# Expert blocks begun inside the last attention step with four tables, and the last norm in eight groups

**Profile.** One profiled execution on the slowest core, in us unless ns is written; L12 is line 12 of the kernel. 1 busy time (PEld: TensorE's weight loads), 2 busy tenths in 40 slices (PEclk: granted clock), 3 DMA queues, 4 the chain that ended last, 5 costly groups with the idle time before them and its releaser, 6 DMA issues.

```text
span 461.0 us, 10470 instructions
## 1 busy us (share of the span) xinstructions
PE 400.1 (87%) x3147; PEld 289.1 (63%) x3147; DVE 311.4 (68%) x831; ACT 303.9 (66%) x682; POOL 267.1 (58%) x425
## 2 busy tenths in 40 slices
PE   2489999899999999999999879984998999999550
PEld 1256677566666667666767545652796899999420
DVE  2666777677777877778778676877666655554354
ACT  4545877777887878878778645782566566666222
POOL 8745453656577896497785335757174634343343
PEclk9997999999999999999999968996798999999966
DMA  4388655974627622313313300013021221111143
GB/s 120 101 228 244 230 173 147 250 229 154 190 79 179 194 82 51 115 46 70 102 61 70 102 15 32 25 43 75 19 61 51 65 60 42 45 51 37 33 161 91
DMA packets 40810, 47.54 MB, mean 103 GB/s; under 512 B 5923, under 2 KB 33954, under 8 KB 40754
## 3 DMA queue, kind: packets, MB, share of 16 engines
q1 hardware_dynamic: 38452, 42.64, 32.9%
q0 software_dynamic: 2304, 4.24, 2.8%
HBM read 24.10 MB, written 23.22 MB: 103 GB/s over the span
## 4 chain that ended last, share of the span: by engine, by line
PE 56%; POOL 15%; DVE 13%; issue 6%; DMA 4%; SPq 4%; ACT 2%; POOLq 0%; ACTq 0%; DVEq 0%
PE bank L586 10%; PE bank L550 9%; PE bank L608 8%; PE bank L456 4%; PE bank L486 4%; DVE negmax L1162 4%; PE bank L491 3%; PE bank L470 3%; PE bank L528 3%; PE bank L453 2%; PE bank L568 2%; PE bank L458 2%; PE bank L624 1%; POOL parts L1395 1%; DMA qk_parts<-parts 1%
## 5 line engine op out<-in xcount | busy, mean ns | idle before, releaser
L1162 DVE TENSOR_REDUCE negmax<-bank 128x2 f32<-128x512 f32 x256 | 169.7, 686 | 68.0 <-PE bank L550 67.8
L816 ACT ACTIVATE probs<-bank 128x512 f32<-128x512 f32 x256 | 145.1, 597 | 31.5 <-PE bank L586 29.9
L586 PE MATMUL bank<-qstack,kstack 128*128 128x256 f32 x512 | 123.9, 325 | 1.4 <-DVE negmax L1162 0.8
L550 PE MATMUL bank<-kstack,qstack 96*128 96x512 f32 x256 | 106.8, 423 | 9.8 <-DVE negmax L1162 6.4
L586 PEld LDWEIGHTS bank<-qstack,kstack 128*128 128x128 f32 x512 | 84.3, 194 | 39.3 <-ACT probs L816 20.0
L608 PE MATMUL bank<-probs,vones 128*18 128x256 f32 x1024 | 70.2, 393 | 0.7 <-ACT probs L816 0.7
L1320 POOL DMA_INDIRECT expert_out<-probs,qk x39 | 38.2, 981 | 49.7 <-DVE probs L1095 45.7
L550 PEld LDWEIGHTS bank<-kstack,qstack 96*128 96x128 f32 x256 | 50.1, 197 | 15.1 <-DVE negmax L1162 7.4
L608 PEld LDWEIGHTS bank<-probs,vones 128*18 128x18 f32 x1024 | 24.1, 99 | 30.1 <-issue 15.1
L747 ACT ACTIVATE probs<-bank 128x512 f32<-128x512 f32 x39 | 23.3, 598 | 27.5 <-PE bank L458 27.5
L801 ACT ACTIVATE qstack<-bank 32x128 fp32r<-32x128 f32 x128 | 34.2, 267 | 7.7 <-PE bank L568 6.0
(11 more groups left out here) (205 smaller groups left out, 742.1 us busy)
## 6 DMA issues: line engine op xcount, KB each, us to landing
slots<-rows SPq DMA_DIRECT2D x17, 520.0 KB, 4.8
qk_parts<-parts SPq DMA_DIRECT2D x16, 512.0 KB, 2.7
qstack<-qk_parts SPq DMA_DIRECT2D x48, 128.0 KB
kstack<-qk_parts SPq DMA_DIRECT2D x192, 32.0 KB
w_raw<-L_ffn_W SPq DMA_DIRECT2D x16, 256.0 KB, 4.7
w1h<-expert_out SPq DMA_DIRECT2D x4, 512.0 KB, 5.5
qstack<-slots SPq DMA_DIRECT2D x30, 65.0 KB, 1.9
out<-probs SPq DMA_DIRECT2D x4, 256.0 KB, 2.3
```

Source lines behind the costliest of these rows:

```text
L550: nc.tensor.matmul(row_bank(mid, h)[:], q[0:BIAS_ROW, h // GH, i * P:i * P + P], k[0:BIAS_ROW, two:two + 2, :], start=True, stop=True).the ...
L586: mm = nc.tensor.matmul(st_bank[n % 3][:, i * SEQ:i * SEQ + SEQ], kstack[main % 3][:, head, i * P:i * P + P], qstack[main % 3][:, head // ...
L816: nc.scalar.activation(probs[:, n % NP].rearrange("p i t -> p (i t)"), st_bank[n % 3][:], ACT.Exp, scale=SCALE).then_inc(exp_done, 1)
L1162: nc.vector.tensor_reduce(negmax[mid % 2][:, two:two + 2, i], row_bank(mid, h)[:].rearrange("p (j t) -> p j t", j=2), AX.X, ALU.max, negat ...
```

**Timings so far.**

| | before |
|---|---|
| median of three runs | 458.48 us (458.07 to 461.73) |
| profiled execution | 462.82 us, span 461.0 us |
| TensorE matmuls busy | 400.1 us (87%) |
| TensorE weight loads busy | 289.1 us (63%) |
| VectorE busy | 311.4 us (68%) |
| ScalarE busy | 303.9 us (66%) |
| GpSimd busy | 267.1 us (58%) |

**Reference program.**

```python
x = x + attention_layer(layernorm(x))      # 16 heads of 8, softmax, no mask applied; returns x + z
x = x + moe_layer(layernorm(x))
# moe_layer(x):
q, k, v = x @ Wq + bq, x @ Wk + bk, x @ Wv + bv      # q and k with rotary embedding, 16 heads of 8
x1 = layernorm(x + softmax_attention(q, k, v) @ Wo + bo) * g1 + be1
probs = softmax(x1 @ Wg + bg)                         # 8 experts
topk_p, topk_i = top_k(probs, 2); topk_p /= sum(topk_p)
moe = sum over the 2 chosen experts e: topk_p[e] * (gelu(x1 @ W1[e] + b1[e]) @ W2[e] + b2[e])   # hidden 512
return layernorm(x1 + moe) * g2 + be2
```

**Change tried.** The blocks of experts begin within step 15, the last attention step: the transposes of the first two blocks stand at h = 12 and 13, and the first block step at h = 15, in other banks than before. Transposes and logits of task 14 move behind them. There are four tables instead of three, and each table is split into counts, rows and used rows, which stand between different block steps. The gate picks on the logits less their maximum instead of on exponentials, with fewer operations; the constants and the running sums of the first part move from VectorE to GpSimd. The additions of be2 to x move from step 15 into block steps 13 to 16. The last norm goes by eight groups of two tiles instead of four of four: the read-back is issued on two queues, the root is a ScalarE Sqrt with a reciprocal on VectorE instead of a power on GpSimd, VectorE scales five groups with fused operations, and ScalarE and GpSimd scale groups 1, 3 and 5. The sums of groups 3 to 7 are TensorE's, with the part from x1 ahead of the wait for the read-back.

```diff
-PHASES = ((8, 9), (12, 17), (16, 39))
+PHASES = ((8, 9), (12, 17), (14, 21), (16, 39))
...
-        h_bank, ht_bank, y_bank, xt_bank = banks[0:2], banks[2:4], (banks[5], banks[4]), banks[6]
-        first_sum, second_sum = row_of(in_probs, NX * FF, 2, TB)
-        sums = (first_sum, second_sum, banks[0], banks[1])
+        h_bank, ht_bank, y_bank, xt_bank = banks[3:5], banks[0:2], (banks[5], banks[2]), banks[6]
+        sums = (*xf[0:3], *(banks[i][:, 0:QT * D] for i in (3, 4, 6, 7, 0)))
+        POOL_PARTS = (1, 3, 5)
+        V_PARTS = tuple(g for g in range(PARTS) if g not in POOL_PARTS)
...
+                for g in range(0, PARTS, 2):
+                    back(sp, g)
...
+                def add_rows(g):
+                    nc.tensor.matmul(sums[g].rearrange("p (i d) -> p i d", i=QT), ident[:], rows[:, part_tiles(g), 0:D], start=True, stop=False)
+                def add_back(g):
+                    to = sums[g].rearrange("p (i d) -> p i d", i=QT)
+                    pe.wait_ge(y_back[g], 16)
+                    nc.tensor.matmul(to, ident[:], y_rows[:, part_tiles(g), 0, :], start=False, stop=False)
+                    nc.tensor.matmul(to, ident[:], y_rows[:, part_tiles(g), 1, :], start=False, stop=True).then_inc(sum_ready, 1)
...
-                            if h == 14: tail_x1()
-                            if h == 15: tail_logits()
+                            if h == 14 and s < TASKS - 1: tail_x1(tail)
+                            if h == 15 and s < TASKS - 1: tail_logits(tail)
...
+                        if s == TASKS - 3 and h == 8:
+                            count_spots(0)
                         if h == 11 and mid is not None:
+                            if s == TASKS - 3:
+                                pe.wait_ge(index_ready, 1)
                             max_rows(mid, 0)
-                        if s == TASKS - 3 and h == 12:
-                            count_spots(0)
-                        if s == TASKS - 1 and h == 7:
-                            count_spots(1)
+                        if s == TASKS - 1:
+                            if h == 9: count_spots(1)
+                            if h == 12:
+                                load_expert(0)
+                                turn_x(0)
+                            if h == 13: turn_x(1)
+                            if h == 15: block_step(0)
...
+                tail_x1(TASKS - 2)
                 values(tail, 3)
-                load_expert(0)
-                turn_x(0)
-                turn_x(1)
-                block_step(0)
+                block_step(1)
+                tail_logits(TASKS - 2)
                 tail_zt()
-                block_step(1)
+                block_step(2)
                 tail_z2()
-                block_step(2)
+                block_step(3)
+                tail_out()
+                block_step(4)
                 count_spots(2)
-                tail_out()
-                block_step(3)
-                block_step(4)
                 block_step(5)
-                tail_x1()
+                pe.wait_ge(index_ready, 3)
+                tail_x1(tail)
                 block_step(6)
-                tail_logits()
+                tail_logits(tail)
                 block_step(7)
                 block_step(8)
                 block_step(9)
                 count_spots(3)
                 for k in range(10, NBLK + 2):
                     block_step(k)
-                for q in range(2, QUARTERS):
-                    add_up(q)
+                pe.wait_ge(gelu_done, NBLK)
+                pe.wait_ge(xl_done, NBLK)
+                pe.wait_ge(hl_done, NBLK)
+                for g in range(3, PARTS):
+                    add_rows(g)
+                for g in range(3, PARTS):
+                    add_back(g)
...
+                def root(g):
+                    if g == 0:
+                        act.wait_ge(eps_set, 1)
+                    act.wait_ge(stat2_ready, g + 1)
+                    nc.scalar.activation(rstd2[:, 0, part_tiles(g)], mv2[:, part_tiles(g), 1], ACT.Sqrt, bias=eps_col[:]).then_inc(root_ready, 1)
...
-                    link(nc.vector.scalar_tensor_tensor(cand[:, tiles], picks[:, 0, tiles], -4.0, prob[:, tiles], ALU.mult, ALU.add))
+                    link(nc.vector.scalar_tensor_tensor(picks[:, 0, tiles], cand[:, tiles], 0.0, ranks_of(tiles.stop - tiles.start), ALU.is_ge, ALU.mult))
+                    first_of_equals(picks[:, 0], tiles)
+                def gate_rest(part):
+                    tiles = GATE_TILES[part]
+                    link(nc.vector.scalar_tensor_tensor(rest[:, tiles], picks[:, 0, tiles], -TAKEN, cand[:, tiles], ALU.mult, ALU.add))
+                    nc.vector.tensor_reduce(second[:, tiles], rest[:, tiles], AX.X, ALU.max).then_inc(cand_ready, 1)
+                    dve.wait_ge(cand_ready, part + 1)
                 def gate_second(part):
                     tiles = GATE_TILES[part]
-                    pick(picks[:, 1], cand, tops[:, 1], tiles)
+                    to = picks[:, 1, tiles]
+                    link(nc.vector.tensor_tensor(to, rest[:, tiles], spread(second, tiles), ALU.is_equal))
+                    link(nc.vector.tensor_tensor(to, to, ranks_of(tiles.stop - tiles.start), ALU.mult))
+                    first_of_equals(picks[:, 1], tiles)
...
+                def last_center(g):
+                    dve.wait_ge(stat2_ready, g + 1)
+                    for i in range(QT):
+                        n = QT * g + i
+                        nc.vector.scalar_tensor_tensor(xf[g][:, i * D:i * D + D], sums[g][:, i * D:i * D + D], mv2[:, n, 0:1], g2_all[:],
+                                                       ALU.subtract, ALU.mult)
+                def last_rstd(g):
+                    tiles = part_tiles(g)
+                    dve.wait_ge(root_ready, g + 1)
+                    link(nc.vector.reciprocal(rstd2[:, 0, tiles], rstd2[:, 0, tiles]))
+                    if g in POOL_PARTS:
+                        nc.vector.scalar_tensor_tensor(rstd2[:, 1, tiles], mv2[:, tiles, 0], -1.0, rstd2[:, 0, tiles], ALU.mult, ALU.mult
+                                                       ).then_inc(shift_ready, 1)
+                def last_scale(g):
+                    for i in range(QT):
+                        n = QT * g + i
+                        last = nc.vector.scalar_tensor_tensor(xf[g][:, i * D:i * D + D], xf[g][:, i * D:i * D + D], rstd2[:, 0, n:n + 1], x[:, n, :],
+                                                              ALU.mult, ALU.add)
+                    last.then_inc(v_out_ready, 1)
...
-                            if h == 1: gate_scores(0)
-                            if h == 3: gate_first(0)
-                            if h == 6: gate_second(0)
-                            if h == 9: gate_shares(0)
-                            if h == 13: gate_index(0)
+                            if h == 0: gate_scores(0)
+                            if h == 1: gate_first(0)
+                            if h == 2: gate_rest(0)
+                            if h == 4: gate_second(0)
+                            if h == 9: gate_index(0)
+                            if h == 11: gate_shares(0)
                         if s == TASKS - 2:
-                            if h == 7: gate_alt(0)
+                            if h == 5: gate_alt(0, 0, 3)
+                            if h == 7: gate_alt(0, 3, 6)
+                            if h == 9: gate_alt(0, 6, 8)
                         if s == TASKS - 1:
-                            if h == 0: gate_scores(1)
-                            if h == 1: gate_first(1)
-                            if h == 2: gate_second(1)
-                            if h == 4: gate_shares(1)
-                            if h == 5: block_table(0)
-                            if h == 6: gate_alt(1)
-                            if h == 8: gate_index(1)
-                            if h == 11: block_table(1)
-                            if h == 10:
+                            if h == 0:
+                                table_counts(0)
+                                table_rows(0)
+                            if h == 2:
+                                gate_scores(1)
+                                gate_first(1)
+                                gate_rest(1)
+                            if h == 3:
+                                gate_second(1)
+                                gate_sums(1)
+                            if h == 5:
                                 dve.wait_ge(st_ready, HEADS * (TASKS - 1))
                                 link(nc.vector.memset(ones_rows.bitcast(F32), 0.0))
                                 nc.vector.memset(ones_rows[0:2].bitcast(F32), 1.0).then_inc(ones_set, 1)
-                                for q in range(QUARTERS // 2):
-                                    last_base(q)
-                            if h == 12: x1_rows(tail)
-                            if h == 13:
```

(156 more changed lines are left out.)

286 lines of the change are left out of this document (149 added, 137 removed).

**Forecast.** The prediction took TensorE to set the pace nearly everywhere (400.1 us of the 461.0 us span). Terms of 7, 2, 1, 3 and 6 us sum to 19 us off 458.5 us, so 440 us, with 431 to 448 us 8 times in 10.

**Effect.** Slower: a run takes 1.2% more time than it did.

The change makes the kernel slower: 463.9 us, median of four runs (463.18 to 467.63), against 458.58 us (458.07 to 461.73) for the kernel before on the same chip. The ratio is 1.0124, with a 95% interval of 1.0073 to 1.0175.

What follows compares the result with a forecast made beforehand.

Steps and rivals of the forecast that it cites:

- attention ahead of the seam: Attention's last scores before the first expert block: taken as over by about 312 us, with no gain or loss counted.
- the seam: Between attention and expert blocks: first block straight behind the last scores, about 2 us of work moved behind it; 7 us.
- the gate's chain in step 13: TensorE nearly idle in 267 to 270 us, then half clock: shorter chains and GpSimd sums may avoid it; 3 us.
- The third table: Among the expert blocks, 352 to 358 us: four tables in pieces shorten TensorE's wait, despite more VectorE work; 1 us.
- the clock behind the seam: TensorE at granted clock 0.50 in 324 to 327 us, where the expert blocks start: 2 us counted for the clock.
- The last norm: End of kernel: eight groups and fused operations need about 11 to 12 us of VectorE instead of 18; 6 us.
- The counter that the prediction named: VectorE's small chains between first blocks delay residuals, drop the clock: about 460 us; chances 0.04 within 1%, 0.02 slower.

**Why the prediction was wrong.**

The prediction was 440.0 us, 18.5 us faster; the kernel came out 5.3 us slower, at 463.9 us against 458.58 us.

**The main cause.** The change also moves GpSimd's sends of gate rows to earlier attention steps, from 2, 8 and 6 in steps 13, 14 and 15 to 5, 9 and 2, and puts two of them in step 13 (before: none) and three in step 14 (before: two) ahead of the norm of the finished task. GpSimd works in order of its program. So the norm waits for sends that wait for VectorE's gate, and TensorE, whose next instructions are the transposes of that norm's result, stands still for 4.03 us at 275 us and 3.27 us at 298.5 us. After each stall it works at half clock, to about 287 and 307.5 us. With all of the change but the sends, which go back to their old steps and places, the kernel took 457.11 us, while the unaltered change took 465.57 us and the kernel before 461.94 us on the same chip: 8.5 us by the medians, which is more than the whole loss. The converse holds too: the kernel before, with only four of its own sends moved ahead of the norm, took 471.65 us against 461.14.

Place and number both count. With the five sends behind the norm but still in steps 13 and 14, the change took 462.53 us (before, beside it, 461.14 us): TensorE waited 7.0 us for GpSimd's part of the row maxima instead, which stood behind five and six sends in a row.

**The step that failed: attention ahead of the seam, put at nothing.** The seam is the place between attention's last scores and the first expert block. For it the prediction counted 7 us and 2 us for the clock, and it let attention end when it did before. Measured from the end of the scores of heads 10 to 12 to the first up projection, the seam did shrink, from 13.1 us (309.18 to 322.24) to 5.1 us (316.00 to 321.07). Of these 8.0 us some 2.8 are TensorE's work that is now done behind it, which leaves 5.2 us for the 7 counted. But these scores now end 6.8 us later, so the first block begins only 1.2 us sooner. The prediction never asked what had to be early for it: the sends of the first eight tiles must be out before the first block can read its rows. One send is 1.26 us of GpSimd's queue and there are 16, 20 us on an engine that in these steps also makes a norm on TensorE's path.

Even these 5.2 us are in part luck. The prediction took the scores to be over by about 312 us, but two matmuls of the last head still ran at 315.40 us in the kernel before, behind TensorE's wait of 3.68 us for GpSimd's norm. And the changed kernel needed no wait for the rows of its first block, since attention came late; with the sends put back TensorE waited 4.29 us for them, and the same stretch took 8.1 us (307.09 to 315.18), 5.0 us less than before. There the first block began 7.1 us ahead of before, with some 2 us of work moved behind it, where the seam and the gate's chain in step 13 had been counted at 10 us together.

**The gate's chain in step 13, 3 us: it came, at 4.8 us, and was taken back at once.** The prediction hoped that shorter VectorE chains would fill TensorE's gap there. Before, TensorE had 0.55 us of work in 267 to 270 us and did the transposes of the finished task at 280.33 us. In the changed kernel it was full there and was ready for them at 274.94 us, 5.4 us sooner, of which 0.6 are an earlier start of this stretch. That is about 4.8 us. The wait of 4.03 us for GpSimd came right there.

**The third table, 1 us, and the clock behind the seam, 2 us.** Four tables in pieces were to shorten a wait among the blocks, and the closed seam to keep the clock up. From the first up projection to the issue of the read-back are 114.4 us (321.07 to 435.44) against 113.6 (322.24 to 435.79). About 2.8 us of TensorE's work of the last tasks now lies in it (transposes 0.6, values 1.6, logits 0.5), so the rest is some 2 us shorter, against 3 us counted. The granted clock in 324 to 327 us was 0.88 instead of 0.50, and 354 to 360 us shows TensorE busy for 5.96 of 6 us; no run tells the two terms apart.

**The last norm, 6 us: mis-sized.** It gave nothing. The kernel before with the eight groups alone measured 461.56 us, a ratio of 0.9991 with an interval from 0.9959 to 1.0023. The prediction counted 11 to 12 us of VectorE instead of 18. But 18 us was the time from VectorE's first to its last operation, of which it worked 11.67 us, and the change gave it more work. Before and after (start:end, length, busy of TensorE, its weight loads, VectorE, ScalarE and GpSimd, clock, DMA share, GB/s):

```profile
439.77:457.79 18.02, 6.48 (x10) 2.61 (x10) 11.67 (x42) 6.30 (x16) 10.13 (x18) 0.69 0.34 113
```

```profile
439.41:456.03 16.62, 6.18 (x20) 4.84 (x20) 15.81 (x65) 5.81 (x15) 7.21 (x10) 0.71 0.34 121
```

VectorE's idle time went from 6.4 to 0.8 us, as intended, but 65 operations of 15.81 us took its place, and the chain took 16.6 us. Rows of the changed kernel's last norm, all engines (start, us, instruction, idle before):

```profile
439.41 0.43 DVE L1152 TENSOR_TENSOR probs<-w1h 128x256 f32<-128x256 f32 x1 [7.09 <-DMA w1h<-expert_out]
...
441.55 1.29 DVE L1171 SCALAR_TENSOR_TENSOR probs<-probs,mv,g_all 128x128 f32<-128x128 f32 x2
441.59 1.28 ACT L808 ACT_TABLE_LOAD   x1 [9.65 <-DVE mv L1163]
...
443.60 0.61 DVE L1187 SCALAR_TENSOR_TENSOR probs<-probs,rstd,x 128x128 f32<-128x128 f32 x2
...
444.92 0.62 DVE L1171 SCALAR_TENSOR_TENSOR probs<-probs,mv,g_all 128x128 f32<-128x128 f32 x2
...
446.58 1.09 DVE L1187 SCALAR_TENSOR_TENSOR probs<-probs,rstd,x 128x128 f32<-128x128 f32 x2
...
446.80 0.72 POOL L1465 TENSOR_TENSOR probs<-probs,g_all 128x256 f32<-128x256 f32 x1 [4.11 <-ACT probs L815]
...
453.44 0.61 DVE L1171 SCALAR_TENSOR_TENSOR probs<-bank,mv,g_all 128x128 f32<-128x128 f32 x2
...
453.63 0.72 POOL L1465 TENSOR_TENSOR probs<-probs,g_all 128x256 f32<-128x256 f32 x1 [1.87 <-ACT probs L815]
...
454.16 1.15 DVE L1187 SCALAR_TENSOR_TENSOR probs<-probs,rstd,x 128x128 f32<-128x128 f32 x2
...
455.42 0.61 DVE L1187 SCALAR_TENSOR_TENSOR probs<-probs,rstd,x 128x128 f32<-128x128 f32 x2
```

Part of VectorE's 15.81 us is GpSimd's doing: its pair of scaling operations in L1187 takes 0.61 us with GpSimd idle and 1.08 to 1.15 us in the three places where it overlaps one of GpSimd's operations, 1.5 us in all, and the pair in L1171 at 441.55 us takes 1.29 us beside GpSimd's sums against 0.62 at 444.92 us. The root's table load isn't on the chain. It took ScalarE 1.28 us at 441.59 us, and the root was done at 443.17 us, while VectorE worked without a wait until it took the root up at 443.43 us. "ScalarE: Activation LUTs" of the Trainium skill, in "What `ACT_TABLE_LOAD` costs", prices the load at 1283 ns, and the trace agrees with its 1.28 us. The 1.4 us by which VectorE's chain is shorter (16.6 against 18.0 us before) don't reach the end either: the span ends 5.4 us after VectorE's last operation, before 3.2 us.

**The counter that the prediction named** came out near the measured time, at 460 us, but by another way, so its nearness is luck. It was VectorE's small chains between the first blocks. With the second table's chain moved from the first two blocks to around block step 3, on top of the sends put back, the kernel took 456.77 us, against 457.11 without that move. The other chains there weren't moved.

**What stays open.** With the sends put back the change gains 4.8 us, not 19. Against the trace of before, the first block begins 7.1 us sooner, the blocks take 2.4 us more, and the last norm 0.6 us more. Of the end, what fills the last 3.5 us after the final store's data have landed (457.9 to 461.4 us; before 1.4 us) wasn't isolated: SyncE's queue shows a last wait of 3.1 us for TensorE's queue there, before 0.7 us, and why isn't known. Every kernel with the eight groups shows 5.3 or 5.4 us of span after VectorE's last operation. And the profiled execution of before took 4 us more than its median, so no trace shows where its usual executions save them.

**What to carry to other kernels.**

- When a stage is started earlier, ask which transfers must be out before it, on whose queue they are issued, and what stands behind them there. An indirect DMA of 1.26 us of GpSimd is cheap alone; five or six in a row aren't, on an engine that also makes a small operand for TensorE.
- A send that waits for another engine makes everything behind it wait too. Put it behind the work that TensorE needs next, and if there is more than one such piece in a step, spread the sends among them.
- A closed gap between two stages is worth only what the second one's start moves. Read the start in both traces before the gap is called a gain.
- The time from an engine's first to its last operation isn't its work. Where its waits are to be removed by giving it more operations, add up these operations first: 11.67 us of work in 18.02 became 15.81 in 16.62.

**What the runs showed of the hardware.**

**TensorE's clock after an idle stretch.** The granted clock was 1.00 in 273 to 276 us, TensorE was then busy 0.03 us in 276 to 279, and the clock was 0.50 from 279 to 285 us though it worked without a pause. Where that stall was taken away, the stretch from 276 to 288 us ran at 1.00. "TensorE: Matmul & The Clock Gate" of the Trainium skill, in "What's actually happening", says that the half rate is the default and that activity releases it; the trace agrees, and it shows what a short stall costs: after 4.03 us idle came some 8 us at half rate.

**VectorE beside GpSimd.** The same pair of VectorE operations (L1187, two tensors from SBUF, 128x128) took 0.61 us at 443.60 and 455.42 us with GpSimd idle, and 1.08 to 1.15 us while GpSimd ran an operation. A pair with one tensor in a PSUM bank (L1171 at 453.44 us) stayed at 0.61 us, though GpSimd began one at 453.63; the same pair with both in SBUF took 1.29 us beside GpSimd (441.55 us) and 0.62 us without it (444.92 us). "GPSIMD Engine Reference" of the Trainium skill, in "Key points", says that the two share SBUF interfaces, with contention for VectorE's instructions with two inputs from SBUF. The rows agree, with 0.5 to 0.7 us for a pair. So work that was handed to GpSimd to relieve VectorE was in part paid for on VectorE.
